# Feed-forward weights from a second queue, and the first token tiles normalised and multiplied by halves

**Profiler page.** How to read it: one execution, slowest core, us unless ns; L and a number is a source line. 1 busy time by engine, 2 the same in 40 slices (tenths; PEclk the granted TensorE clock), 3 DMA queues, 4 the chain that set the end, 5 groups by cost and what they waited for, 6 DMA issues and landing times.

```text
span 133.5 us, 2194 instructions; the slowest of 8 cores (132.5 to 133.5 us)
## 1 busy us (share of the span) xinstructions
PE 125.1 (94%) x794; PEld 110.7 (83%) x794; DVE 88.7 (66%) x227; ACT 72.6 (54%) x144; POOL 64.6 (48%) x75
## 2 busy tenths in 40 slices
PE   5969999999999999999997989999999899999990
PEld 5958885998888899779787778888999799999980
DVE  0388794884665867988896886867979167354321
ACT  4037999975889135055541284637376631977300
POOL 2222295329899859715326349303358002467510
PEclk9999999999999999999999999999999999999998
DMA  4899960000000000000000000000000000300022
GB/s 136 150 336 279 356 202 0 0 2 2 0 5 0 0 0 0 0 0 5 0 0 0 0 2 5 0 0 0 0 0 0 5 0 0 157 0 5 0 79 79
DMA packets 3033, 6.02 MB, mean 45 GB/s; under 512 B 592, under 2 KB 720, under 8 KB 3024
## 3 DMA queue, kind: packets, MB, share of 16 engines
q1 hardware_dynamic: 3024, 5.90, 14.5%
HBM read 4.85 MB, written 1.05 MB: 44 GB/s over the span
## 4 chain that ended last, share of the span: by engine, by line


## 5 line engine op out<-in xcount | busy, mean ns | idle before, releaser
L444 POOL TENSOR_TENSOR hid_lo<-hid,hid_hi 128x512 fp32r<-128x512 f32 (+1 forms) x28 | 29.2, 1060 | 22.7 <-ACT hid_hi L534 22.7
L667 DVE TENSOR_TENSOR hid<-gated,up_ps 128x512 f32<-128x512 f32 (+1 forms) x30 | 17.4, 580 | 11.8 <-PE up_ps L760 6.9
L432 POOL TENSOR_TENSOR rstd<-var_eps,minus_half 128x2 f32<-128x2 f32 x12 | 9.4, 785 | 30.4 <-DVE var_eps L627 30.4
L760 PE MATMUL gate_ps<-xt_hi,gate_up_hi 128*128 128x512 f32 (+1 forms) x62 | 17.0, 356 | 0.3 <-ACT xt_hi L513 0.3
L525 ACT ACTIVATE gated<-gate_ps 128x512 f32<-128x512 f32 (+1 forms) x24 | 11.7, 489 | 10.2 <-PE gate_ps L760 9.5
L760 PE MATMUL gate_ps<-xt_lo,gate_up_hi 128*128 128x512 f32 (+1 forms) x62 | 16.5, 347 | 0.0
L760 PE MATMUL up_ps<-xt_hi,gate_up_hi 128*128 128x512 f32 (+1 forms) x62 | 16.2, 342 | 0.0
L760 PE MATMUL up_ps<-xt_lo,gate_up_hi 128*128 128x512 f32 (+1 forms) x62 | 16.1, 342 | 0.0
L534 ACT ACTIVATE hid_hi<-hid 128x512 fp32r<-128x512 f32 (+1 forms) x30 | 15.8, 540 | 0.3 <-DVE hid L667 0.3
L621 DVE BATCH_NORM_STATS2 bn<-resid 128x6 f32<-128x256 f32 x24 | 9.0, 417 | 5.7 <-DMA resid<-x 5.5
L760 PEld LDWEIGHTS gate_ps<-xt_lo,gate_up_hi 128*128 128x128 f32 x62 | 10.6, 189 | 1.9 <-DVE xt_lo L650 0.4
(11 more groups left out here) (133 smaller groups left out, 337.9 us busy)
## 6 DMA issues: line engine op xcount, KB each, us to landing
gate_up_int<-gate_up SPq DMA_DIRECT2D x6, 256.0 KB, 7.0
resid<-x SPq DMA_DIRECT2D x4, 256.0 KB, 5.8
turned_qk<-down SPq DMA_DIRECT2D x1, 768.0 KB, 9.8
cross<-qkv SPq DMA_DIRECT2D x2, 256.0 KB, 10.0
rope_sb<-rope SPq DMA_DIRECT2D x1, 512.0 KB, 10.0
out<-resid SPq DMA_DIRECT2D x1, 512.0 KB, 2.6
out<-resid SPq DMA_DIRECT2D x2, 256.0 KB, 2.0
prob<-qkv SPq DMA_DIRECT2D x1, 256.0 KB, 10.4
```

What stands on the lines that cost most here:

```text
L432: nc.gpsimd.tensor_tensor(rstd[:, half], var_eps[:, half], minus_half[:], ALU.pow).then_inc(rstd_ready, 1)
L444: nc.gpsimd.tensor_tensor(hid_tile(hid_lo, m), hid[:, m % 3, tokens], hid_tile(hid_hi, m).bitcast(F32), ALU.subtract).then_inc(hid_lo_read ...
L667: nc.vector.tensor_tensor(hid[:, m % 3, tokens], gated[:, m % 2, tokens], up_ps[m % 2][:, tokens], ALU.mult).then_inc(hid_ready, 1)
L760: product = nc.tensor.matmul(out, lhs_t, rhs, start=(first and n == 0), stop=(last and n == len(terms) - 1))
```

**Old kernel.**

- time, median of 3 runs: 135.07 us
- time of the profiled execution: 135.39 us
- its span, slowest core (core 2): 133.5 us
- spans of the eight cores: 132.7, 132.5, 133.5, 132.6, 132.7, 132.8, 133.3, 132.7 us
- granted clock of the eight cores: 0.995 to 1.0
- busy share of the span: PE 94%, PE weight load 83%, DVE 66%, ACT 54%, POOL 48%
- power on GpSimd (L432): 12 times, 785 ns each
- turned half copied to its high part, ACT (L513): 6 times, 593 ns each
- gate and up weights, 6 loads of 256 KB: 7.0 us from issue to landing (median)
- x, 4 loads of 256 KB: 5.8 us from issue to landing (median)

**Task.**

```python
x = x + 0.5 * ffn(layernorm(x), w_gate, w_up, w_down)   # h = silu(x wg) * (x wu); h wd
x = x + attention(layernorm(x), wq, bq, wk, bk, wv, bv)
x = x + 0.5 * ffn(layernorm(x), w_gate, w_up, w_down)
# x: (16, 512, 256) float32; hidden 768; the ffn weights are int32 times 1/127
# layernorm: (x - mean) / sqrt(var + 1e-5)
```

**Modification.** Each core's first two chunks of gate and up weights are issued from ScalarE's queue, ahead of its other work, and no longer from SyncE's. DVE normalises the first half before it takes the statistics of the second, and takes the statistics of the second batch's first half before it makes the low part of the second half. ScalarE copies the first turned half before it converts any weights, and converts chunks 0, 1, (the second half's copy,) 2 before its first SiLU. TensorE does chunk 0 and chunk 1 for the first half of the tokens, then both for the second half; the sum of products is unchanged.

```diff
 PLAN
-    warm 28, norm 0 0, warm 4, norm 0 1, chunk 0, chunk 1, norm 1 0, chunk 2, ...
+    warm 18, norm 0 0, warm 8, part 0 0, norm 0 1, part 1 0, part 0 1, part 1 1, norm 1 0, chunk 2, ...
 "scalar"
-    gate_up_weight_hi 0, norm_hi 0 0, norm_hi 0 1, gate_up_weight_hi 1, silu 0, gate_up_weight_hi 2, silu 1,
+    norm_hi 0 0, gate_up_weight_hi 0, gate_up_weight_hi 1, norm_hi 0 1, gate_up_weight_hi 2, silu 0, silu 1,
 "vector"
-    statistics 0 0, statistics 0 1, normalise_early 0 0, normalise_early 0 1, norm_lo 0 0, norm_lo 0 1,
-    statistics 1 0, hidden 0, normalise_early 1 0, hidden 1, statistics 1 1, hidden 2, norm_lo 1 0,
+    statistics 0 0, normalise_early 0 0, statistics 0 1, norm_lo 0 0, normalise_early 0 1, statistics 1 0,
+    norm_lo 0 1, normalise_early 1 0, hidden 0, hidden 1, statistics 1 1, hidden 2, norm_lo 1 0,
 SyncE
                 load_x(0, 0)
                 load_x(0, 1)
-                load_gate_up(0)
-                load_gate_up(1)
                 load_x(1, 0)
 ScalarE
+            for h in range(2):
+                act.dma_start(gate_up_int[:, h], w_gate_up[:, h]).then_inc(gate_up_loaded[h], 16)
             act.wait_ge(made, 4)
             open_table(0, ACT.Silu)
 TensorE
+                SIDES = ((GATE, gate_ps, gate_ready), (UP, up_ps, up_ready))
+                def weights_of(m):
+                    if run == 0 and m < CHUNKS:
+                        wait(gate_up_ready, m + 1, CHUNKS)
+                def part(m, half):
+                    tokens = tokens_of((half,))
+                    weights_of(m)
+                    for w, ps, ready in SIDES:
+                        wait(turned_hi, TURNS["norm", 0, half] + 1, len(TURNS))
+                        products(ps[m][:, tokens], with_hi(m, w, 0, tokens), last=False)
+                    for w, ps, ready in SIDES:
+                        with_lo(m, w, ps, ready, (half,))
```

More of the change, by code:

```diff
@@ L99 @@
 PLAN = steps_of("""
-    warm 28, norm 0 0, warm 4, norm 0 1, chunk 0, chunk 1, norm 1 0, chunk 2, chunk 3, chunk 4, norm 1 1, chunk 5, chunk 6, down 0 0,
+    warm 18, norm 0 0, warm 8, part 0 0, norm 0 1, part 1 0, part 0 1, part 1 1, norm 1 0, chunk 2, chunk 3, chunk 4, norm 1 1, chunk 5, chunk 6, down 0 0,
     down 0 1, down 0 2, chunk 7, down 0 3, norm 2 0, chunk 8, chunk 9, norm 2 1, chunk 10, chunk 11, project 0 0,
@@ L156 @@
     "scalar": steps_of("""
-    gate_up_weight_hi 0, norm_hi 0 0, norm_hi 0 1, gate_up_weight_hi 1, silu 0, gate_up_weight_hi 2, silu 1,
+    norm_hi 0 0, gate_up_weight_hi 0, gate_up_weight_hi 1, norm_hi 0 1, gate_up_weight_hi 2, silu 0, silu 1,
     hidden_hi 0, gate_up_weight_hi 3, norm_hi 1 0, silu 2, hidden_hi 1, gate_up_weight_hi 4, silu 3, hidden_hi 2,
-    gate_up_weight_hi 5, down_weight_hi 0, silu 4, down_weight_hi 1, qkv_weight_hi 0, down_weight_hi 2,
-    hidden_hi 3, norm_hi 1 1, silu 5, hidden_hi 4, weight_check 0, hidden_hi 5, silu 6, weight_check 1,
@@ L161 @@
[L161 to L165, removed]
@@ L166 @@
-    rotated_hi 1 1, tanh 13, hidden_hi 12, exponent 1 0, tanh 14, hidden_hi 13, tanh 15, exponent 1 1, tanh 16,
-    prob_hi 1 0, hidden_hi 14, tanh 17, prob_hi 1 1, hidden_hi 15, hidden_hi 16, exponent 1 2, hidden_hi 17,
-    prob_hi 1 2, exponent 1 3, silu_table, normalise 5 0, prob_hi 1 3, norm_hi 5 0, silu 18, silu 19, normalise 5 1, silu 20,
+    gate_up_weight_hi 5, down_weight_hi 0, silu 4, down_weight_hi 1, qkv_weight_hi 0, down_weight_hi 2, hidden_hi 3,
+    norm_hi 1 1, silu 5, hidden_hi 4, weight_check 0, hidden_hi 5, silu 6, weight_check 1, qkv_weight_hi 1,
@@ new lines @@
+    weight_check 2, qkv_weight_hi 2, hidden_hi 6, silu 7, normalise 2 0, norm_hi 2 0, hidden_hi 7, silu 8,
+    normalise 2 1, silu 9, hidden_hi 8, norm_hi 2 1, silu 10, weight_check 3, hidden_hi 9, silu 11, weight_check 4,
+    hidden_hi 10, hidden_hi 11, exp_table, rotated_hi 0 0, values_hi 0, rotated_hi 0 1, norm_hi 3 0, exponent 0 0,
+    prob_hi 0 0, exponent 0 1, prob_hi 0 1, exponent 0 2, norm_hi 3 1, exponent 0 3, prob_hi 0 2, normalise 4 0,
+    prob_hi 0 3, norm_hi 4 0, normalise 4 1, rotated_hi 1 0, norm_hi 4 1, values_hi 1, tanh 12, rotated_hi 1 1,
@@ L169 @@
+    tanh 13, hidden_hi 12, exponent 1 0, tanh 14, hidden_hi 13, tanh 15, exponent 1 1, tanh 16, prob_hi 1 0,
+    hidden_hi 14, tanh 17, prob_hi 1 1, hidden_hi 15, hidden_hi 16, exponent 1 2, hidden_hi 17, prob_hi 1 2,
+    exponent 1 3, silu_table, normalise 5 0, prob_hi 1 3, norm_hi 5 0, silu 18, silu 19, normalise 5 1, silu 20,
     hidden_hi 18, silu 21, hidden_hi 19, norm_hi 5 1, silu 22, hidden_hi 20, silu 23, hidden_hi 21, hidden_hi 22,
-    silu 24, hidden_hi 23, silu 25, silu 26, hidden_hi 24, hidden_hi 25, silu 27, hidden_hi 26, silu 28,
@@ L171 @@
-    hidden_hi 27, silu 29, hidden_hi 28, hidden_hi 29
+    silu 24, hidden_hi 23, silu 25, silu 26, hidden_hi 24, hidden_hi 25, silu 27, hidden_hi 26, silu 28, hidden_hi 27,
+    silu 29, hidden_hi 28, hidden_hi 29
 """),
     "vector": steps_of("""
-    statistics 0 0, statistics 0 1, normalise_early 0 0, normalise_early 0 1, norm_lo 0 0, norm_lo 0 1,
-    statistics 1 0, hidden 0, normalise_early 1 0, hidden 1, statistics 1 1, hidden 2, norm_lo 1 0,
-    normalise_early 1 1, hidden 3, hidden 4, norm_lo 1 1, hidden 5, hidden_lo 4, hidden_lo 5, fed 0 0, hidden 6,
@@ L177 @@
[L177 to L186, removed]
@@ L187 @@
-    hidden 24, hidden 25, hidden 26, hidden 27, hidden 28, fed 3 0, hidden 29, fed 3 1, fed 3 2, fed 3 3
+    statistics 0 0, normalise_early 0 0, statistics 0 1, norm_lo 0 0, normalise_early 0 1, statistics 1 0,
+    norm_lo 0 1, normalise_early 1 0, hidden 0, hidden 1, statistics 1 1, hidden 2, norm_lo 1 0, normalise_early 1 1,
+    hidden 3, hidden 4, norm_lo 1 1, hidden 5, hidden_lo 4, hidden_lo 5, fed 0 0, hidden 6, fed 0 1, statistics 2 0,
+    fed 0 2, hidden 7, fed 0 3, statistics 2 1, norm_lo 2 0, hidden 8, hidden 9, norm_lo 2 1, hidden 10, hidden 11,
@@ new lines @@
+    rope_products 0 0, rope_products 0 1, fed 1 0, fed 1 1, statistics 3 0, values_lo 0, key_lo 0, fed 1 2, fed 1 3,
+    normalise_early 3 0, row_max 0 0, norm_lo 3 0, statistics 3 1, row_max 0 1, prob_lo 0 0, normalise_early 3 1,
+    row_max 0 2, attended 0 0, prob_lo 0 1, row_max 0 3, norm_lo 3 1, attended 0 1, statistics 4 0, prob_lo 0 2,
+    rope_products 1 0, prob_lo 0 3, attended 0 2, attended 0 3, statistics 4 1, norm_lo 4 0, rope_products 1 1,
+    norm_lo 4 1, values_lo 1, opening 12, total, hidden 12, key_lo 1, opening 13, row_max 1 0, hidden 13, row_max 1 1,
@@ new lines @@
+    opening 14, hidden 14, opening 15, hidden 15, prob_lo 1 0, opening 16, hidden 16, opening 17, hidden 17,
+    attended 1 0, prob_lo 1 1, row_max 1 2, attended 1 1, statistics 5 0, row_max 1 3, prob_lo 1 2, fed 2 0, fed 2 1,
+    attended 1 2, prob_lo 1 3, fed 2 2, norm_lo 5 0, attended 1 3, statistics 5 1, fed 2 3, hidden 18, hidden 19,
+    hidden 20, hidden 21, norm_lo 5 1, hidden 22, flag, hidden 23, hidden 24, hidden 25, hidden 26, hidden 27,
+    hidden 28, fed 3 0, hidden 29, fed 3 1, fed 3 2, fed 3 3
@@ L808, in with_lo @@
                         last.then_inc(ready, 1)
-                def chunk(m):
[L811 to L818, removed]
-                            known(*gated_done(m - 2))
[L820 to L852, removed]
@@ new lines, in chunk @@
+                def chunk(m):
+                    stream, h, halves = stream_of(m), hidden_of(m), halves_of(m)
+                    n, tokens = NORM_OF_STREAM[stream], tokens_of(halves)
+                    weights_of(m)
+                    if run == 0 and 2 < m < CHUNKS:
+                        known(*gated_done(m - 2))
+                    for w, ps, ready in SIDES:
+                        if h == 0 and w == GATE:
+                            if m == FULL_STEPS + CHUNKS:
+                                wait(*gated_done(m - 2))
+                                known(turned_hi, TURNS["norm", n, halves[-1]] + 1, len(TURNS))
+                            wait(turned_hi, TURNS["norm", n, halves[-1]] + 1, len(TURNS))
+                            known(*gated_done(m - 2))
+                            known(out_taken, earlier_in_bank(("chunk", m), f"gate{m % 2}", OUTS), len(OUTS))
+                        if m == 2 * CHUNKS + 1:
+                            wait(qk_taken, 4 * BATCHES, 4 * BATCHES)
+                            known(*gated_done(m - 2))
+                            known(hid_ready, m - 1, CHUNK_STEPS)
+                        wait(*(gated_done(m - 2) if w == GATE else (hid_ready, m - 1, CHUNK_STEPS)))
+                        if h < 2:
+                            reuse(out_taken, earlier_in_bank(("chunk", m), f"{('gate', 'up')[w]}{m % 2}", OUTS), len(OUTS))
+                        products(ps[m % 2][:, tokens], with_hi(h, w, n, tokens), last=False)
+                        with_lo(m, w, ps, ready, halves)
@@ L965, in program @@
                     pe.wait_ge(weight_lo_ready, 2)
```

(2 more changed lines are left out.)

**Effect.**

| | before | after |
|---|---|---|
| time, median | 135.0 us (134.49 to 135.34, 4 runs) | 139.43 us (138.08 to 139.6, 4 runs) |
| ratio | | 1.031 (95% interval 1.027 to 1.034) |
| profiled execution: time, span of the slowest core | 135.39, 133.5 us | 139.43, 137.5 us |

The change made the kernel 3% slower; 134.5 us with a range of 133.8 to 135.3 was forecast. The profiled executions before and after show the loss core by core. "x landed" is the start of the first statistics, which waited for it; "first product" is the first matmul of chunk 0; "third turn" is the first turn of the second batch, which follows chunks 0 and 1.

What follows compares the result with a forecast made beforehand. TensorE, nearly always busy after its first product, was bound by chunk 2's start: 0.9 us sooner on core 2, 0.1 to 0.6 on core 0. With the slowest core deciding, a 0.6 us gain gave 134.5 us, range 133.8 to 135.3.

Steps and rivals of the forecast that it cites:

- That TensorE waits for data ahead of chunk 2, and that the end moves with the start of chunk 2: Whole kernel: TensorE is busy 94% of the span from its first product, so chunk 2's start sets the end.
- The failed step: Start of the kernel: if first weights still land at 7.39 us, first product comes 1.6 us sooner on core 2.
- The other side: Start: weights share DMA engines, x lands 1 us later, second half holds all cores; near 135.6 us; chance of slower 0.17.
- The gain of the new order: Ahead of chunk 0: first product about 1.6 us sooner on core 2 and 0.5 us sooner on core 0.
- 0.4 us for the halves: Chunks 0 and 1: by halves a chunk takes 2.24 us instead of 1.81, which costs 0.4 us.
- the forecast 0.6 us: Whole kernel: the net gain in time, set by the slowest core, was put at 0.6 us.

**Why the prediction failed.**

**The main cause.** The time went up because the two loads of the first weights, issued from ScalarE's queue at the same moment as x, hold x back. x for tiles 0 and 1 landed at 4.25 to 6.90 us on the eight cores after the change, and at 3.38 to 3.52 before. With the two loads moved and nothing else changed the kernel before went from 134.95 to 139.15 us (ratio 1.028, of the whole change's 1.031). With the loads alone put back, the changed kernel took 135.76 us (ratio 1.004). Every core ended 119.7 to 120.2 us after the first turn of the second batch, which follows chunks 0 and 1, so what was lost ahead of that turn went to the end in full.

**That TensorE waits for data ahead of chunk 2, and that the end moves with the start of chunk 2** was right, by those same 120 us.

**The failed step: that x and the weights would land when they did before.** The forecast added up 6.62 us for the x of tiles 2 and 3 and 7.39 for the weights, both from the trace of before, took for granted that the x of tiles 0 and 1 would still be there at 3.4 to 3.5, and let only the orders on the engines change. But the change also moved the transfers. In SyncE's queue x had been issued ahead of the weights; now the weights' packets took turns with it on the same 16 DMA engines, and were the slower ones (on core 4, the extreme, 82 of them took 53.0% of the engines' time from 1 to 4 us and 99 of x 20.2%). On cores 0, 2 and 4 the two queues together also moved less, 0.26 to 0.38 MB against 0.55 to 0.56 before; why is open. With the loads alone moved, x and the weights landed within 0.2 us of each other on seven cores, at 4.7 to 7.5 us. The weights gained, but they were not what the kernel then waited for.

**The other side was named, and mis-sized.** The prediction gave it as the strongest way to a slower kernel that the weights share the DMA engines with x, so that x lands 1 us later, the second half holds all cores and the kernel ends near 135.6 us. x landed 0.9 to 3.4 us later, and the slowest core sets the time. The second half did not hold TensorE: its turn ran straight behind the products before it.

**The clock was not in the sum.** The change cuts the transposes ahead of the first turn from 28 to 18, which end at 5.1 to 5.7 us, and the first turn came as late as 9.35 us. On the two slowest cores, 0 and 4, the granted clock then fell to 0.50 and stayed there until about 15 us. The late x alone is enough for that: with only the loads moved and all 28 transposes kept, the granted clock was at 0.50 for some 3 to 7 us on five of the eight cores. With 34 transposes in place of 18 core 4, with x and the first turn at the same time, reached the first turn of the second batch 1.86 us sooner, and the kernel took 137.91 us. The Trainium skill (TensorE: Matmul & The Clock Gate, "What's actually happening") says that the throttled state is the default and that activity releases it; these rows agree, with 0.50 behind the idle stretch and 1.00 where the transposes filled it.

On core 4, where the third turn (the first of the second batch) moved from 12.94 to 17.50 us, the 4.56 us divide so: 1.54 because the first turn moved from 7.55 to 9.09 (x 3.26 us later, less what the turn had waited behind the warm transposes and the second statistics), 1.86 by the clock, and the remaining 1.16 between first and third turn at full clock, 6.55 us against 5.39. The last goes with the new order rather than with the late x, and that order about cancels itself here: with the loads put back this core's first turn ran at 6.34 us, 1.2 sooner than before the change. The late x is then some 2.7 us of this core's loss (9.09 against 6.34) and the clock 1.9.

**The gain of the new order was half right.** The first product was forecast 0.5 us sooner on a core whose x is in time, and with the loads put back it was 0.51 us sooner on average. The cost against it, 0.4 us for the halves, was too small: from first product to third turn the stretch took 4.80 us instead of 4.09. At full clock, with 34 transposes, it took 4.60 on every core. On core 4 the products by halves then cost 4.23 us against 4.10 before the change, 0.13 and not 0.4; the other 0.36 is the turn of the second half, which used to run before the first product and was not in the sum. The rest, 0.2 us on average with the loads put back, falls mostly on two cores: on the slowest TensorE still ran slowly (eight transposes in 1.91 us instead of 1.04), and on another it waited 0.56 us for the second half's low part, because DVE stood waiting 1.02 us for the second batch's x, whose statistics the new order puts first. So the new orders, the halves and the shorter warm-up together are no gain but a loss of 0.4% (0.2 to 0.6), and the forecast 0.6 us did not show in the time: the core that was slowest before reached the second batch 0.7 us sooner (13.03 us against 13.73), but others became the slowest. How much of the 0.4% is the shorter warm-up was not tried.

**What to carry to other kernels.**

A second issuing queue can take from the first: here, with the same loads in the kernel and only the queue of two changed, the first x landed 1.2 to 3.9 us later. Put on the second queue only what may delay the first, and in a sum of waits never take the landing times from a trace in which the transfers were issued in another order. Before a load is moved forward, ask which transfer is the first that anybody waits for, and keep everything else behind it. Where a warm-up on TensorE bridges a wait for data, size it by the latest arrival on the slowest core and not by the typical one; here 34 transposes in place of 18 gave 1.5 us back, although on the four cores whose x came at 4.6 to 4.8 us they held the first turn back by 0.4 to 0.7 us.

**What the runs showed of the hardware that was not expected.**

- Two queues share the DMA engines by when their transfers were issued, not always in equal parts. Issued together, they alternated (82 and 99 packets on core 4 from 1 to 4 us). Issued at 3.66 us, behind six transfers of 256 KB that the other queue had issued and of which the first had just landed, the second queue moved no packet on the slowest core until 9 us while the first moved 645 (308 from 3 to 6 us and 337 from 6 to 9), about what was left of those six; on all eight cores it moved none before 6 us. The Trainium skill (DMA: Bandwidth & Descriptors, "Queues, rings and completion order") says that each DMA engine round-robins between the queue rows it has work for; the first case agrees. In the second the later queue moved nothing on any core for about 2 us or more after its loads were issued; whether the engines already had its work by then the trace does not show, and why it was held back was not tried.
- The granted clock in the record reads 1.00 in the first microseconds, but TensorE's transposes of 128 columns ran at 6 or 7 per microsecond from 2 to 5 us and at 12 from 6 to 7 us in the kernel with 34 of them ahead of the first turn (core 4). On core 1 of the kernel after, the eight warm transposes took 1.91 us, with a recorded clock of 1.00, as on core 4 with 0.50 (1.92 us). So slow durations also occur where the recorded clock does not fall, and here the durations are the better witness.
- With the two loads back in SyncE's queue x landed at 3.50 to 4.00 us, where it had landed at 3.38 to 3.52 in the kernel before, though the order of its transfers was the same. With the two loads on ScalarE's queue but issued only once x had landed it was 3.66 to 4.03. It is one profiled execution of each; this stays open.
